# The stage between the two layers: norms moved to ScalarE, the output bias to TensorE, x + beta kept on GpSimd, two halves in flight instead of one

**Trace summary.** How to read it: one execution, slowest core, us unless ns; L and a number is a source line. 1 busy time by engine, 2 the same in 40 slices (tenths; PEclk the granted TensorE clock), 3 DMA queues, 4 the chain that set the end, 5 groups by cost and what they waited for, 6 DMA issues and landing times. The chain is left out here.

```text
span 4466.4 us, 151603 instructions
## 1 busy us (share of the span) xinstructions
PE 3774.9 (85%) x64084; PEld 3020.3 (68%) x64084; DVE 3939.4 (88%) x4546; ACT 2772.0 (62%) x3289; POOL 2350.4 (53%) x1014
## 2 busy tenths in 40 slices
PE   8889788888888888888888885776598889898986
PEld 4555566666666666666666664655498889898986
DVE  5666799999999999999999997999599889888986
ACT  3333466666666666666666661222398888898885
POOL 1111599999999999999999995444000000000000
PEclk9999899999999999999999997888799999999998
DMA  6776321221221212212212203444311221222121
GB/s 216 226 230 219 85 57 34 56 57 33 57 51 39 56 39 51 58 33 57 57 33 57 50 16 124 152 152 133 119 61 43 85 85 52 76 82 84 59 68 59
DMA packets 296749, 368.46 MB, mean 82 GB/s; under 512 B 89953, under 2 KB 257249, under 8 KB 290017
## 3 DMA queue, kind: packets, MB, share of 16 engines
q1 hardware_dynamic: 296160, 359.26, 26.9%
HBM read 222.37 MB, written 136.84 MB: 80 GB/s over the span
## 5 line engine op out<-in xcount | busy, mean ns | idle before, releaser
L645 ACT ACTIVATE attend_probs<-attend_probs,const_exp_bias 128x1024 f32<-128x1024 f32 x1024 | 1177.9, 1150 | 660.4 <-DVE attend_probs L678 656.5
L678 DVE SCALAR_TENSOR_TENSOR attend_probs<-attend_s_ps,layer_clip_mask 128x1024 f32<-128x1024 f32 x1024 | 1206.0, 1206 | 85.7 <-PE attend_s_ps L594 85.2
L1404 PE MATMUL attend_acc<-attend_high,attend_positive 128*128 128x65 bf16 x8192 | 1084.3, 197 | 111.2 <-DVE attend_negative L1489 80.7
L1404 PE MATMUL attend_acc<-attend_low,attend_positive 128*128 128x65 f16 x8192 | 1084.6, 196 | 19.6 <-issue 19.5
L1404 PE MATMUL attend_acc<-attend_high,attend_negative 128*128 128x65 bf16 x8192 | 1084.3, 196 | 9.2 <-issue 9.1
L1404 PE MATMUL attend_acc<-attend_low,attend_negative 128*128 128x65 f16 x8192 | 1083.9, 197 | 5.2 <-issue 5.2
L1436 ACT ACTIVATE attend_sign<-attend_src_row,attend_factors 128x2048 int8<-128x2048 f32 x512 | 987.6, 1989 | 120.4 <-DVE attend_positive L1484 104.4
L594 PE MATMUL attend_s_ps<-attend_q_high,attend_k_split 128*128 128x512 f16 x2048 | 799.6, 390 | 279.5 <-DVE attend_probs L678 213.4
L688 DVE TENSOR_TENSOR attend_rest<-attend_probs 128x1024 f16<-128x1024 f32 x512 | 965.2, 1885 | 0.0
L1404 PEld LDWEIGHTS attend_acc<-attend_high,attend_positive 128*128 128x128 fp8e4 x8192 | 823.6, 101 | 116.6 <-issue 114.5
L1404 PEld LDWEIGHTS attend_acc<-attend_low,attend_positive 128*128 128x128 fp8e4 x8192 | 813.1, 99 | 21.2 <-issue 21.1
(11 more groups left out here) (120 smaller groups left out, 7103.3 us busy)
## 6 DMA issues: line engine op xcount, KB each, us to landing
attend_src_row<-src_rows SPq DMA_DIRECT2D x32, 1024.0 KB, 5.4
v_split<-project_v_out SPq DMA_DIRECT2D x32, 520.0 KB, 3.0
v_whole<-project_v_sum SPq DMA_DIRECT2D x32, 520.0 KB, 4.8
attend_values<-v_split SPq DMA_DIRECT2D x32, 520.0 KB, 6.9
attend_whole<-v_whole SPq DMA_DIRECT2D x32, 520.0 KB, 8.2
v_ones<-finish_v SPq DMA_DIRECT2D x16, 1040.0 KB, 7.4
attend_values<-v_ones SPq DMA_DIRECT2D x32, 520.0 KB, 3.3
project_x_in<-in_x SPq DMA_DIRECT2D x32, 512.0 KB, 5.8
```

The costliest lines, as they stand in the source:

```text
L645: nc.scalar.activation(probs[u % P_RING][:], probs[u % P_RING][:], ACT.Exp, bias=c.exp_bias[:], scale=SCALE).then_inc(probs_ready, 1)
L678: nc.vector.scalar_tensor_tensor(out=probs[u % P_RING][:], in0=s_ps[u % S_RING][:], scalar=-RAW_CLIP, in1=c.clip_mask[:, KT * j:KT * (j + ...
L1404: mm = nc.tensor.matmul(to[:, side * DV:(side + 1) * DV], matrices[side][:, j2, cols], part[:, side, j, :], start=first, stop=False, skip_ ...
```

**Old kernel.**

| what | value |
|---|---|
| time, median of 3 runs | 4462.08 us (4460.25 to 4472.93) |
| time of the profiled execution | 4468.19 us, span 4466.4 us |
| busy over the whole span | PE 85%, DVE 88%, ACT 62%, POOL 53% |
| finishing stage, first mark of its GpSimd work to the first load of the next stage | 2686.4 to 3175.7 us |
| busy per 40 us from 2940 to 2980 us | PE 30.70, DVE 37.17, ACT 13.72, POOL 19.15 us, DMA share 0.61, 194 GB/s, granted clock 0.89 |
| period of one half: start of L1090 on VectorE | 2900.82, then 2930.12 us: 29.3 us |
| start of the last half's L1069 | 3143.92 us, 8 operations in 3.30 us; no addition of GpSimd beside it |
| TensorE without a pause, from the first turn of the output to the last product by Wo | 2879.67 to 2899.44 us |
| L1077, second pass of the first norm, a half | 3.26 us |
| L1043, statistics of a half, twice | 2.71 us each, the aggregation L1047 0.64 us each |
| L919, power of 8 columns on GpSimd | 1.70 us |

**Computes.**

```python
# end of layer 0, ctx is the attention's output [8, 2048, 256]
out = ctx @ Wo.T + bo
out = out + x
mu = jnp.mean(out, axis=-1, keepdims=True)
var = jnp.mean(jnp.square(out - mu), axis=-1, keepdims=True)
out = (out - mu) * jax.lax.rsqrt(var + EPS) * gamma + beta
x = _layernorm(x + out)              # no gain and no bias in this one
# start of layer 1
q = (x @ W).reshape(B, N, H, D)      # H = 4, D = 64
e_src = jnp.einsum('bnhd,d->bnh', q, a_src)
e_dst = jnp.einsum('bnhd,d->bnh', q, a_dst)
```

**Change tried.** The stage is written out for all 16 halves instead of a loop over graphs, and goes through them with more of them in flight: in step n, TensorE does the front of half n + 1 and the back of half n - 2.

- The output bias bo is split into three bf16 rows and added in PSUM by a 128x128 by 128x256 bf16 product ahead of each product by Wo. GpSimd's x + bo is gone; VectorE adds x straight to PSUM's sum.
- GpSimd adds beta into x in place after the residual sum has used x. It also makes minus mean, and minus mean times the reciprocal deviation, for 8 columns each, and copies the edge terms.
- ScalarE applies both norms (scale and bias, one operation for each tile of 256 columns, 16 a half).
- VectorE keeps the residual sum and the statistics, and gains two operations over a whole half (128x2048): times gamma, and plus x + beta. Its three passes of 8 operations a half (L1069, L1077, L1090) are gone.
- W's columns are laid out by head, with the two edge columns ahead of the 64 of the head, so that one copy of ScalarE takes a tile instead of two. The rows of values in DRAM are 67 wide instead of 65, and layer 1's attention reads 65 of the 67.

```diff
+    HALVES = 2 * B
+    V1 = H * VW
...
+        x_in = [sb(f"x_in{i}", [P, TILES, F], F32) for i in range(3)]
...
+        x_mid = [sb(f"x_mid{i}", [P, TILES, F], F32) for i in range(2)]
...
+        outT = sb("outT", [P, CHUNKS, FC, 2, P], F32)
+        v1 = [sb(f"v1_{i}", [P, H, TILES, VW + 1], F32) for i in range(2)]
+        edge = [sb(f"edge{i}", [P, TILES, 2, H], F32) for i in range(2)]
...
+            def take_rstd(n, norm):
+                i = n % 2
+                pool.wait_ge(moments_ready[norm], n + 1)
+                if n >= 1:
+                    pool.wait_ge(shift_ready[norm], n)
+                nc.gpsimd.tensor_tensor(minus_mean[norm][:], moments[norm][i][:, :, 0], minus_one[:], ALU.mult)
+                nc.gpsimd.tensor_tensor(var_eps[norm][:], moments[norm][i][:, :, 1], c.eps[:, 0:TILES], ALU.add
+                                        ).then_inc(variance_ready, 1)
+                pool.wait_ge(variance_ready, count[0] + 1)
+                if n >= 2:
+                    pool.wait_ge((normed, out_ready)[norm], TILES * (n - 1) if norm == 0 else n - 1)
+                nc.gpsimd.tensor_tensor(rstd[norm][i][:], var_eps[norm][:], c.minus_half[:, 0:TILES], ALU.pow
+                                        ).then_inc(rstd_ready, 1)
+                pool.wait_ge(rstd_ready, count[0] + 1)
+                nc.gpsimd.tensor_tensor(shift[norm][i][:], minus_mean[norm][:], rstd[norm][i][:], ALU.mult
+                                        ).then_inc(shift_ready[norm], 1)
+                count[0] += 1
...
+            def copy_edges(n):
...
+                nc.gpsimd.tensor_copy(edge[i][:], v1[i][:, :, :, 0:2].rearrange("p h t s -> p t s h")
+                                      ).then_inc(edge_ready, 1)
...
+            def shift_x(n):
+                pool.wait_ge(added, CHUNKS * (n + 1))
+                nc.gpsimd.tensor_tensor(x_in[n % 3][:], x_in[n % 3][:],
                                         c.beta[:].unsqueeze(1).to_broadcast([P, TILES, F]), ALU.add
                                         ).then_inc(shifted, 1)
...
+            count = [0]
+            for n in range(HALVES + 1):
+                if n < HALVES:
+                    take_rstd(n, 0)
+                    shift_x(n)
+                if n >= 3:
+                    copy_edges(n - 3)
+                if n >= 1:
+                    take_rstd(n - 1, 1)
+            for n in range(HALVES - 2, HALVES):
+                copy_edges(n)
...
                 def project(k):
...
+                    if n >= 1:
+                        pe.wait_ge(added, CHUNKS * (n - 1) + k + 1)
                     for t in range(2):
+                        nc.tensor.matmul(o_ps[k][:, t, :], ones[:], bo_rows[:], start=True, stop=False)
+                        if t == 0:
+                            pe.wait_ge(turned_copied, CHUNKS * n + k + 1)
                         for fc in range(FC):
                             mm = nc.tensor.matmul(o_ps[k][:, t, :], contextT[k % 2][:, fc, t, :],
...
+                                                  c.woT[:, fc, :], start=False, stop=fc == FC - 1)
                     mm.then_inc(projected, 1)
...
+            def back(n):
+                i = n % 2
+                pe.wait_ge(out_ready, n + 1)
...
+                    count = CHUNKS * n + k
+                    if k < 2 and n + 3 < HALVES:
+                        pe.wait_ge(turned_copied, CHUNKS * (n + 4) - 1 + k)
+                    else:
+                        pe.wait_ge(out_copied, count - 1)
...
+                    pe.wait_ge(out_copied, CHUNKS * n + t // 2 + 1)
+                    if TILES * n + t >= 2:
+                        pe.wait_ge(v1_ready, TILES * n + t - 1)
...
+            front(0)
+            for n in range(HALVES + 2):
+                if n + 1 < HALVES:
+                    front(n + 1)
+                if n >= 2:
+                    back(n - 2)
...
+            def first_norm(n, t):
+                i = n % 2
+                if t == 0:
+                    act.wait_ge(shift_ready[0], n + 1)
+                nc.scalar.activation(x_res[i][:, t, :], x_res[i][:, t, :], ACT.Identity,
+                                     bias=shift[0][i][:, t:t + 1], scale=rstd[0][i][:, t:t + 1]).then_inc(normed, 1)
+            def second_norm(n, t):
+                i = n % 2
+                if t == 0:
+                    act.wait_ge(shift_ready[1], n + 1)
+                    if n >= 2:
+                        act.wait_ge(x1_stored[i], DMA * (n // 2))
+                        act.wait_ge(out_turned, CHUNKS * (n - 1))
+                last = nc.scalar.activation(x_out[i][:, t, :], x_mid[i][:, t, :], ACT.Identity,
+                                            bias=shift[1][i][:, t:t + 1], scale=rstd[1][i][:, t:t + 1])
+                if t == TILES - 1:
+                    last.then_inc(out_ready, 1)
...
+            def copy_v1(n, t):
+                i = n % 2
+                act.wait_ge(v1_projected, TILES * n + t + 1)
+                if t == 0 and n >= 2:
+                    act.wait_ge(v1_stored[i], DMA * (n // 2))
+                    act.wait_ge(edge_ready, n - 1)
+                nc.scalar.copy(v1[i][:, :, t, 0:VW], v1_ps[t % 2][:, 0:V1].rearrange("p (h d) -> p h d", h=H)
+                               ).then_inc(v1_ready, 1)
...
+            for k in range(CHUNKS):
+                copy_context(0, k)
+            for n in range(HALVES + 2):
                 for k in range(CHUNKS):
...
+                    if n + 1 < HALVES:
+                        copy_context(n + 1, k)
+                    if 2 <= n:
+                        for t in range(2):
+                            second_norm(n - 2, 2 * k + t)
...
+                    if n >= 2:
+                        copy_out(n - 2, k)
                 for t in range(TILES):
...
+                    if n >= 2:
+                        copy_v1(n - 2, t)
+                    if n < HALVES:
+                        first_norm(n, t)
...
+            def residual(n):
+                i = n % 2
+                dve.wait_ge(x_loaded[n % 3], DMA * (n // 3 + 1))
+                if n >= 2:
+                    dve.wait_ge(mid_ready, n - 1)
+                def add(k):
+                    dve.wait_ge(projected, CHUNKS * n + k + 1)
+                    part = slice(2 * k, 2 * k + 2)
+                    nc.vector.tensor_tensor(x_res[i][:, part, :], o_ps[k][:], x_in[n % 3][:, part, :], ALU.add
+                                            ).then_inc(added, 1)
+                def measure(k):
+                    dve.wait_ge(added, CHUNKS * n + k + 1)
+                    for t in range(2 * k, 2 * k + 2):
+                        last = nc.vector.bn_stats(stats[0][:, t, :], x_res[i][:, t, :])
+                    if k == CHUNKS - 1:
+                        last.then_inc(stats_ready[0], 1)
+                if n >= 1:
+                    dve.wait_ge(moments_ready[0], n)
+                add(0)
+                for k in range(CHUNKS):
+                    if k + 1 < CHUNKS:
+                        add(k + 1)
+                    measure(k)
+            def aggregate(n, norm):
+                i = n % 2
+                dve.wait_ge(stats_ready[norm], n + 1)
+                if n >= 2:
+                    dve.wait_ge(shift_ready[norm], n - 1)
...
                 for t in range(TILES):
...
+                    last = nc.vector.bn_aggr(moments[norm][i][:, t, :], stats[norm][:, t, :])
+                last.then_inc(moments_ready[norm], 1)
...
+            def gain(n):
+                i = n % 2
+                dve.wait_ge(normed, TILES * (n + 1))
+                nc.vector.tensor_tensor(x_res[i][:], x_res[i][:],
+                                        c.gamma[:].unsqueeze(1).to_broadcast([P, TILES, F]), ALU.mult
+                                        ).then_inc(scaled, 1)
+            def add_x(n):
+                i = n % 2
+                dve.wait_ge(scaled, n + 1)
+                dve.wait_ge(shifted, n + 1)
+                if n >= 2:
+                    dve.wait_ge(out_ready, n - 1)
+                nc.vector.tensor_tensor(x_mid[i][:], x_res[i][:], x_in[n % 3][:], ALU.add).then_inc(mid_ready, 1)
...
+            split_bo()
+            for n in range(HALVES + 1):
+                if n < HALVES:
+                    residual(n)
+                    aggregate(n, 0)
+                if n >= 1:
+                    gain(n - 1)
+                    add_x(n - 1)
+                    measure_mid(n - 1)
+                    aggregate(n - 1, 1)
...
+        rows = [sb(f"value_rows{i}", [P, NT, VW + 1], F32) for i in range(2)]
+        values = [t[:, :, 2:VW + 1] for t in rows]
```

More of the change, by code:

```diff
@@ L23 @@
 DV = DH + 1
+VW = DH + 2
 PAIRS = H // 2
@@ L801, in finish_layer0 @@
         v1_ps = [ps(f"v1_ps{i}", [P, 512], F32) for i in range(2)]
-        loaded = [sem(f"loaded{i}") for i in range(2)]
+        context_loaded = [sem(f"context_loaded{i}") for i in range(2)]
+        x_loaded = [sem(f"x_loaded{i}") for i in range(3)]
```

(167 more changed lines are left out.)

140 lines of the change are left out of this document (53 added, 87 removed).

**Estimate beforehand.** TensorE was to bound the finishing stage at about 21 us a period; 17.5 periods, 368 us instead of 489 us, gave 121 us less, some taken off for handover waits: 4350 us, range 4318 to 4388 us.

**Effect.** Change in run time: -2.5%.

The kernel after takes 4352.45 us (median of 4 runs, 4352.07 to 4363.17) against 4466.57 us for the kernel before beside it (4460.25 to 4472.93): a ratio of 0.975, 95% interval 0.9728 to 0.9773. The profiled execution took 4352.07 us, with a span of 4350.3 us, 116.1 us less than before.

| stage | before | after | difference |
|---|---|---|---|
| all ahead of the finishing stage | 2686.4 | 2683.5 | -2.9 |
| finishing stage | 489.3 | 354.0 | -135.3 |
| preparation | 39.3 | 38.8 | -0.5 |
| layer 1's attention | 1251.4 | 1274.0 | +22.6 |

The account below looks back on a forecast made before the run.

Parts of the forecast that it names:

- the sum: Whole kernel: finishing stage 368 us instead of 489 us, other stages hardly moving, so 121 us less before handover waits.
- some 9 us set aside for waits between the engines: Finishing stage: part of the 121 us gain taken back for waits between engines at each handover, some 9 us.
- VectorE set the pace before, and GpSimd's additions held it up: Finishing stage before: VectorE sets 29.3 us a half; GpSimd's two large additions cost it 4.3 and 4.1 us.
- VectorE's need: Finishing stage after: 9.6 us stay, 4.9 us for two new operations, about 4.5 us hold-up; about 19 us a half.
- TensorE takes the lead: Finishing stage after: TensorE sets a period of about 21 us, from a 19.8 us round plus about 2 us.
- 17.5 periods for the stage, 368 us: Finishing stage after: filling and draining over two more steps, shorter at both ends, make 17.5 periods, 368 us against 489.
- ScalarE has about 14 us of work: Finishing stage after: ScalarE's work, estimated from its copies at about 14 us, below TensorE's period of about 21 us.
- The rival, a longer ring of ScalarE, GpSimd and VectorE that keeps the period at 29 us: Finishing stage: serial handing round and mutual blocking keep 29 us, about 4490 us in all; slower by over 0.3% had 0.03.
- The other stages should hardly move: Stages outside the finishing stage: hardly any change, despite weight loading in smaller pieces and 67 instead of 65 columns.

**Why the prediction was right, and which of its terms were off.**

The time came out at 4352.45 us, where 4350 us and a range of 4318 to 4388 us had been forecast; the direction and its main reason were right. But that it came so close was luck: the finishing stage won 14 us more than the sum had for it, a loss of 22.6 us in layer 1's attention, which the sum did not have, took more than that back, and some 9 us set aside for waits between the engines covered most of the rest.

**Main cause.** The finishing stage fell from 489.3 to 354.0 us, 135 us, because its period for one of the sixteen halves fell from 29.3 to 19.65 us. That took two things together: VectorE's busy time in a half shrank from 26.7 us (53.42 us in two periods) to 18.0 us (36.61 of 40 us, at 19.65 us a period), and more than one half is in flight, so that TensorE no longer waits for the chain through one norm, for which it stood still some 8 to 9 us of each 29.3 before. With the new division of work but one half in flight the stage still took 471.4 us, and 462.0 us with the first norm earlier in ScalarE's order: 18 and 27 of the 135 us, and the whole kernel stood at 4475.57 and 4459.31 us. No other order was tried. The other way round, many halves in flight with VectorE's old passes, was not tried; the 26.7 busy us of each 29.3 would leave about 2.6 us a half to win. That is an estimate from the trace of the kernel before, not a run.

**VectorE set the pace before, and GpSimd's additions held it up: right.** The forecast was that each addition of 128x2048 on GpSimd costs VectorE nearly its own length. With x + bo taken off GpSimd alone, and nothing moved to ScalarE, the pass beside it fell from 6.76 to 2.67 us, the stage to 431.6 us and the kernel to 4403.97 us. In the kernel after, the one addition that stayed makes VectorE's addition 6.68 instead of 2.29 us: 4.4 us, where 4.5 had been taken. VectorE's need was put at 19 us a half and came out at 18.0. The Trainium skill, page "GPSIMD Engine Reference", section "Specifications", says that GpSimd's SBUF interfaces are shared with VectorE and contend with its instructions in a 2-port mode or with two SBUF inputs. The trace agrees for two SBUF inputs: the addition of two SBUF tensors went from 2.29 to 6.68 us. The pass that went from 2.67 to 6.76 us reads one SBUF tensor and two columns of scalars, so the rule covers it only in a 2-port mode; no run here shows in which mode it ran.

**TensorE takes the lead: right, its size off.** Taken was a period of 21 us: a round of 19.8 us in the kernel before, and about 2 us for one turn more and the bias products. It is 19.65 us, with TensorE busy 38.61 of 40 us. The round itself was misread. Its start at 2879.67 us, in the table before, lies within the output's turns, which had begun at 2878.34, so that this round took 21.1 us, and the next one, from 2907.63 to 2927.76, 20.1 us. These are the turns, of the kernel before and then of the kernel after:

```profile
2878.34 3.76 PE L978 MATMUL finish_turn_ps<-const_ident,finish_x_out 128*128 128x128 f32 x16 [8.90 <-DVE finish_x_out L1090]
```

```profile
2872.68 1.04 PE L994 MATMUL finish_turn_ps<-const_ident,finish_x_out 128*128 128x128 f32 x8
...
2873.95 1.15 PE L994 MATMUL finish_turn_ps<-const_ident,finish_x_out 128*128 128x128 f32 x8 [0.24 <-ACT finish_outT L1048]
```

What the sum did not count is what the end of TensorE's wait gives back. In those two rounds the granted clock was 0.87 and 0.92, and the 16 turns, right behind 8 to 9 us without work, took 3.76 and 3.68 us. In the kernel after the clock is 1.00 (2.4 GHz) and the turns take 2.42 us. The bias products cost 0.7 us a half: with them left out the period fell to 18.94 us and the stage to 343.7 us, which also shows that TensorE sets the period.

**17.5 periods for the stage, 368 us: the count was near.** 354.0 us are 18.0 periods of 19.65 us. So this term was 14 us too long: the shorter period took 24 us off it and the half period more put 10 us back.

**ScalarE has about 14 us of work: 15.3 us.** It was busy 31.16 of 40 us. A norm's operation took 0.60 us in the group's mean, a copy of 264 columns 0.38 us. It did not set the period, which followed TensorE's work when the bias products were left out.

**The rival, a longer ring of ScalarE, GpSimd and VectorE that keeps the period at 29 us: out with several halves in flight.** In a steady half VectorE waits 1.56 us for ScalarE's first norm, and only one of its two large operations is held up: the product with gamma keeps its 2.29 us. With one half in flight the period did stay at 27.2 to 27.3 us.

**"The other stages should hardly move": wrong.** Layer 1's attention took 1274.0 instead of 1251.4 us, with equal busy times of TensorE and VectorE. The idle time of TensorE that no event of the profile explains went from 43.5 to 88.0 us. The suspect in plain sight, rows of values 67 instead of 65 wide, was cleared: with them alone the kernel before took 4467.13 us. What costs is where TensorE's code of that loop stands. With eighty-four idle products ahead of it, 168 instructions, and nothing else changed, the kernel after took 4335.21 us instead of 4352.45, and in the profiled executions layer 1's attention took 1240.6 instead of 1274.0 us and that idle time 38.2 instead of 88.0 us. The 17 us between the medians (21 us by their ratios to the kernel before, 0.975 and 0.9703) are the safer size, since that profile is of an execution 15 us under its median and TensorE was busy 11.5 us less in it.

All eight profiles fall into two groups by that idle time. Counted in the compiled programs, the place of the loop within a block of 256 instructions is the same in the kernel before, in the one without x + bo and in the one with wider rows, and 13 instructions on in the one with idle products: these four show 37.7 to 43.5 us, and 1240.6 to 1251.4 us for the stage. It is 101 instructions on in the kernel after, 103 in the two with one half in flight and 161 in the one without bias products: these four show 85.5 to 95.5 us, and 1273.4 to 1281.2 us. That the idle products act by the place alone is argued and not shown: three kernels without them have the same short idle time, but no run has them ahead of the loop with its place unchanged.

The Trainium skill, page "Runtime: NRT & Kernel Launch", section "Instruction fetch mechanics", says that instructions are refilled in blocks of 16 KiB, 256 instructions, and that crossing a block's edge is mostly hidden. The packets of the instruction queue agree in size (550 packets, 9.01 MB, 16.4 KB each). In every profile the stalls come back at the same products of the loop's body, mostly 127 products apart or twice that, and 127 products are 254 instructions with their loads, which fits the edges of blocks. Of the 33792 products, about 264 blocks by that count (an estimate from the page's 256), 62 had such a stall in the kernel after: mostly hidden holds for the edges, and yet 88.0 us were left.

In the four kernels with the long idle time part of it stands at the first product of the loop's body, behind the jump back to its start (in the one without bias products also at the third); in the other four nothing stands there. In the kernel after it is four stalls of 4.7 to 5.0 us, 19.2 us together. The one below comes after 16896 products, which are four of the loop's eight passes (the window gives busy us and number of PE, then of PEld, DVE, ACT and POOL):

```profile
3060.00:3690.25 630.25, 546.84 (x16896) 540.58 (x16896) 542.37 (x764) 546.71 (x323) 19.09 (x12) 0.94 0.23 76
```

```profile
3694.99 0.21 PE L1468 MATMUL attend_acc<-attend_high,attend_positive 128*128 128x65 bf16 x1 [4.77 <-issue]
```

The other 68.8 us, up to 3.5 us each, come inside the body, against 43.5 us in the kernel before. Why one place is dearer than another, the loading of a block itself or what its time falls upon, stays open.

So the ledger of spans is -135.3 in the finishing stage, +22.6 in layer 1, -3.4 elsewhere, together -116.1 us; the forecast had -121 in the stage, some 9 us taken back for waits at the handovers, and 0 in layer 1. Without the unseen term the kernel would have been at about 4330 us, an estimate from the profile; with the idle products it measured 4335.21 us.

**What to carry to other kernels.**

In this kernel large elementwise operations on SBUF that VectorE and GpSimd ran at once took nearly as long as one after the other, so cost a GpSimd addition as time of VectorE too, and compare with an occurrence that has nobody beside it, often the last one. Moving work off the busy engine pays only if the round trip to the engine that takes it over is hidden by other work in flight: here 18 to 27 us without and 135 us with it. When a row of a timeline gives the start of a stretch, look whether the window cut that row: here it hid 1.3 us of a round. After a change to the length of unrolled code, look at the idle time put down to issue in the untouched loops behind it; here a shift of the code by 168 instructions was worth 0.4% (17 of 4352 us), and it will otherwise be credited to the change.

**What the runs showed of the hardware that was not expected.**

The hold-up goes both ways, and catches tiny operations: GpSimd's product of 8 columns took 1.68 us beside VectorE's product with gamma and ended with it, where it takes 0.20 us alone, and its copy of 64 columns took 2.36 us until VectorE's addition had ended, against 0.28 us with VectorE idle. Statistics were not held in any stretch read here; that they never are isn't shown.

The place of TensorE's code in its blocks was worth 23 us of a loop of 1251 us between the kernels before and after, at equal busy times of TensorE, and 17 us between the medians of the kernel after and the same one with idle products ahead of the loop. Part of it is a stall of 4.2 to 5.0 us at the jump back to the loop's start, which appears at some places of the code and not at others.
